# Attention scores in float32 on quarters of TensorE's rows, and a four-step FP4 rounding, in an eight-core decoder kernel

**Profiler page.** One profiled execution on the slowest core, in us unless ns is written; L12 is line 12 of the kernel. 1 busy time (PEld: TensorE's weight loads), 2 busy tenths in 40 slices (PEclk: granted clock), 3 DMA queues, 4 the chain that ended last, 5 costly groups with the idle time before them and its releaser, 6 DMA issues.

```text
span 189.9 us, 3373 instructions; the slowest of 8 cores (183.9 to 189.9 us)
## 1 busy us (share of the span) xinstructions
PE 146.7 (77%) x1080; PEld 107.3 (56%) x1080; DVE 141.3 (74%) x450; ACT 107.1 (56%) x280; POOL 77.6 (41%) x119
## 2 busy tenths in 40 slices
PE   0046899985976999999999999978764468765483
PEld 0035687673653567677776878757553235344372
DVE  3548879675796796985436607749999998999991
ACT  5465287687520057776795779999870263322211
POOL 8658518679020000001213402241633757788610
PEclk9999999999696699999999999999978586999969
DMA  5998004569779100000000000000000000000003
GB/s 71 205 224 290 0 0 156 116 165 299 190 181 240 23 7 12 5 7 3 0 3 0 2 0 3 0 0 2 0 3 0 0 0 0 2 0 0 0 3 112
DMA packets 14498, 11.04 MB, mean 58 GB/s; under 512 B 1616, under 2 KB 13680, under 8 KB 14480
## 3 DMA queue, kind: packets, MB, share of 16 engines
q1 hardware_dynamic: 14480, 10.82, 22.1%
HBM read 6.95 MB, written 3.74 MB: 56 GB/s over the span
## 4 chain that ended last, share of the span: by engine, by line
PE 41%; DVE 35%; DMA 8%; ACT 4%; POOL 4%; issue 4%; SPq 3%; DVEq 0%
DMA x<-in_x 5%; PE bank L662 4%; PE bank L643 4%; PE bank L707 4%; PE bank L647 4%; PE bank L622 4%; DVE nm L1002 4%; DVE wide L1077 3%; PE bank L626 3%; DVE n_st L255 3%; DMA q<-s_q 3%; POOL n_rs L271 2%; DVE q L323 2%; DVE k L333 2%; DVE q L329 2%
## 5 line engine op out<-in xcount | busy, mean ns | idle before, releaser
L271 POOL TENSOR_TENSOR n_rs<-n_ve,neg_half 128x2 f32<-128x2 f32 x28 | 20.1, 725 | 64.0 <-DVE n_ve L266 61.3
L1002 DVE TENSOR_REDUCE nm<-bank 128x4 f32<-128x480 f32 x32 | 19.9, 653 | 7.5 <-PE bank L626 6.5
L281 ACT ACTIVATE xn<-x,n_nb,n_rs 128x128 f32<-128x128 f32 x40 | 17.5, 489 | 12.4 <-DVE n_nb L275 12.4
L1325 ACT ACTIVATE probs<-bank 120x512 f32<-120x512 f32 x32 | 17.6, 600 | 8.4 <-PE bank L647 8.4
L622 PE MATMUL bank<-pen,identb 128*128 128x480 bf16 x32 | 14.3, 448 | 4.4 <-DVE nm L1002 2.8
L824 PE MATMUL bank<-guT,xT 128*128 128x352 f32 x32 | 13.3, 571 | 3.7 <-ACT xT L1237 3.7
L255 DVE BATCH_NORM_STATS2 n_st<-x 128x6 f32<-128x128 f32 x48 | 11.5, 281 | 5.1 <-DMA x<-in_x 4.8
L626 PE MATMUL bank<-k,q 96*128 96x240 bf16 x64 | 14.4, 314 | 0.0
L1237 ACT COPY xT<-bank 128x256 f32<-128x256 f32 x24 | 8.8, 376 | 7.7 <-PE bank L503 7.7
L958 DVE TENSOR_TENSOR x<-bank,x 128x256 f32<-128x256 f32 x12 | 5.1, 422 | 10.0 <-PE bank L512 6.3
L647 PE MATMUL bank<-q,k 100*128 100x128 bf16 x128 | 12.4, 218 | 0.0
(11 more groups left out here) (226 smaller groups left out, 434.9 us busy)
## 6 DMA issues: line engine op xcount, KB each, us to landing
k<-s_k SPq DMA_DIRECT2D x8, 192.0 KB
q<-s_q SPq DMA_DIRECT2D x4, 384.0 KB, 5.0
s_k<-k SPq DMA_DIRECT2D x2, 384.0 KB, 3.5
s_q<-q SPq DMA_DIRECT2D x4, 192.0 KB, 4.1
all_late<-in_all_late SPq DMA_DIRECT2D x1, 755.0 KB, 11.4
all_rows<-in_all_rows SPq DMA_DIRECT2D x1, 576.0 KB, 9.6
x<-in_x SPq DMA_DIRECT2D x4, 128.0 KB, 5.6
ctx<-in_ctxT SPq DMA_DIRECT2D x1, 512.0 KB, 10.8
```

Source lines behind the costliest of these rows:

```text
L271: pool.tensor_tensor(self.rs[:, g, :], self.ve[:, g, :], self.half[:], ALU.pow).then_inc(self.rstd_ready, 1)
L281: last = act.activation(out[:, b, :], x[:, b, :], ACT.Identity, bias=self.nb[:, g, b:b + 1], scale=self.rs[:, g, b:b + 1])
L1002: dve.tensor_reduce(nm[:, g, b, :, 2 * i:2 * i + 2].rearrange("p j s -> p s j"), banks.of["peak", u][:, 0:4 * LC].rearrange("p (s j k) -> ...
L1325: act.activation(probs[:, j % 2, 4 * i:4 * i + 4, :].rearrange("p h q -> p (h q)"), banks.of["score", u][0:LC, :], ACT.Exp, scale=float(HD ...
```

**Timings so far.**

- device time, median of 3 runs: 190.67 us (190.58 to 191.72)
- profiled execution, span of its slowest core: 189.9 us (eight cores: 183.9 to 189.9 us)
- PE busy: 146.7 us (77%)
- DVE busy: 141.3 us (74%)
- ACT busy: 107.1 us (56%)
- POOL busy: 77.6 us (41%)
- chain that ended last: PE 41%, DVE 35%, DMA 8%, ACT 4%, POOL 4%

**Computes.**

```python
x = x + ssm_block(layernorm(x))              # long convolution and gates
x = x + cross_attention(layernorm(x), ctx)   # 16 heads of 8
x = x + low_rank_ffn(layernorm(x))
x = x + self_attention(layernorm(x))
x = x + linear_attention(layernorm(x), ctx)
x = x + fp4_ffn(layernorm(x))                # below

def cross_attention(q, c):
    Q, K, V = heads(q @ w_q.T + b_q), heads(c @ w_k.T + b_k), heads(c @ w_v.T + b_v)
    scores = einsum('bhqd,bhkd->bhqk', Q, K) / sqrt(8)
    scores = where(mask == 0, -1e9, scores)
    return unheads(softmax(scores) @ V) @ w_o.T + b_o

def quant(x):                       # blocks of 16 along the last axis
    scale = max(max(abs(x_block)) / 6, 1e-12)
    idx = searchsorted([.25, .75, 1.25, 1.75, 2.5, 3.5, 5], abs(x_block / scale))
    return [0, .5, 1, 1.5, 2, 3, 4, 6][idx] * sign(x_block) * scale

def fp4_ffn(x):
    h = silu(quant(x) @ quant(w_gate).T) * (quant(x) @ quant(w_up).T)   # 128 -> 352
    return quant(h) @ quant(w_down).T                                   # 352 -> 128
```

**Modification.** Queries and keys stay in float32 and in SBUF. A head has 8 features, so 32 rows hold four heads. GpSimd makes, for each of the four positions of a head in its 32 rows, a copy of the keys (and of the queries) that is zero in all rows but that head's, by a multiplication with a 0/1 column. A product then takes a quarter of PE's rows (`tile_position`), four heads at a time side by side in the moving operand, and the four quarters go to four banks. The mask's penalty and the shifts stand together in a bf16 array `bias_pen` with four rooms, which DVE fills by copies and into whose rows 120 and 121 the shifts are placed, SBUF to SBUF, and a bf16 product with a constant `select` adds both. The bf16 splits, the zeroing of their rooms and the passage of queries, keys and shifts through DRAM are gone. In the FP4 rounding, ACT squares the scaled value into bf16; DVE adds a constant, the square and the value in one instruction, and takes constant and square away in a second one. Both are on DVE, for x, hidden values and weights; for hidden values the first of them writes to PSUM. The weights' scaling and unscaling move to GpSimd. The written orders of all engines and banks are new (not shown).

```diff
-MAGIC = 1.5 * 2 ** 22
-BELOW = 1.0 - 2.0 ** -24
+STEP0 = 85.0 * 2 ** 16
+SQUARED = math.sqrt(2.0 ** 22 / 6)
+SIXTH = (1.0 + 2.0 ** -23) / 6
...
+EARLY += [(n, 1) for n in ("bk", "ss_b", "bq")] + [("own_head", HPG), ("identb", P // 2), ("select", P // 2)]
...
-    def scaling(self, eng, i, x, a, dve):
-        eng.wait_ge(*dve.done(self.name, "scales", i))
-        eng.tensor_tensor(blocks(a), x, spread(self.rs[:, i], QB),
-                          ALU.mult).then_inc(self.scaled, 1)
-    def binades(self, dve, i, a, m):
-        dve.eng.wait_ge(self.scaled, i + 1)
-        dve.mark(dve.eng.tensor_scalar(m.bitcast(I32), a.bitcast(I32), 0x7F800000, None, ALU.bitwise_and),
-                 self.name, "binades", i)
-    def magics(self, dve, i, m):
-        dve.eng.wait_ge(*dve.done(self.name, "binades", i))
-        dve.mark(dve.eng.tensor_scalar(m, m, 1.0, MAGIC, ALU.max, ALU.mult), self.name, "magics", i)
-    def adding(self, dve, i, a, m):
-        dve.eng.wait_ge(*dve.done(self.name, "magics", i))
-        dve.mark(dve.eng.scalar_tensor_tensor(a, a, BELOW, m, ALU.mult, ALU.add), self.name, "added", i)
-    def taking(self, pool, i, a, m, dve):
-        pool.wait_ge(*dve.done(self.name, "added", i))
-        pool.tensor_tensor(a, a, m, ALU.subtract).then_inc(self.rounded, 1)
-    def taking_late(self, dve, i, a, m):
+        dve.mark(dve.eng.reciprocal(self.of(self.rs, i, x), self.of(self.sc, i, x)), self.name, "scales", i)
+    def scaling(self, pool, i, x, a, dve):
+        pool.wait_ge(*dve.done(self.name, "scales", i))
+        pool.tensor_tensor(blocks(a), x, spread(self.of(self.rs, i, x), QB), ALU.mult).then_inc(self.scaled, 1)
+    def squaring(self, act, i, a, m):
+        act.wait_ge(self.scaled, i + 1)
+        act.activation(m, a, ACT.Square, scale=SQUARED).then_inc(self.squared, 1)
+    def adding(self, dve, i, a, m, t):
+        dve.eng.wait_ge(self.squared, i + 1)
+        dve.mark(dve.eng.scalar_tensor_tensor(t, m, STEP0, a, ALU.add, ALU.add), self.name, "added", i)
+    def taking(self, dve, i, a, m, t):
         dve.eng.wait_ge(*dve.done(self.name, "added", i))
-        dve.mark(dve.eng.tensor_tensor(a, a, m, ALU.subtract), self.name, "rounded", i)
-    def unscaling(self, pool, i, a, out, rounded):
-        pool.wait_ge(*rounded)
-        pool.tensor_tensor(out, blocks(a), spread(self.sc[:, i], QB), ALU.mult).then_inc(self.ready, 1)
+        dve.eng.scalar_tensor_tensor(a, m, STEP0, t, ALU.add, ALU.subtract).then_inc(self.rounded, 1)
+    def unscaling(self, pool, i, a, out):
+        pool.wait_ge(self.rounded, i + 1)
+        pool.tensor_tensor(out, blocks(a), spread(self.of(self.sc, i, out), QB), ALU.mult).then_inc(self.ready, 1)
...
-            def peaks(g, b, i):
-                u = U * (GB * g + b) + i
-                out = banks.take(pe, "peak", u, (maxed, u + 1))
-                if u == 0:
+            def peaks(g, b):
+                j = GB * g + b
+                outs = [banks.take(pe, "peak", U * j + i, (maxed, U * j + i + 1)) for i in range(U)]
+                if j == 0:
                     pe.wait_ge(penT_ready, 1)
-                if b == 0 and i == 0:
-                    pe.wait_ge(q_placed, 16 * (g + 1))
-                    pe.wait_ge(k_placed, 48 * (g + 1))
-                pe.matmul(out[:, 0:4 * LC].rearrange("p (h k) -> p h k", h=4), identb[:],
-                          pen[:].unsqueeze(1).broadcast_to([P, 4, LC]), start=True, stop=False)
-                for t in range(2):
-                    pair = 2 * i + t
-                    last = pe.matmul(out[:, 2 * t * LC:2 * (t + 1) * LC].rearrange("p (h k) -> p h k", h=2),
-                                     q6[0:PR, g, pair, b * L:(b + 1) * L], k6[0:PR, g, pair, :, b * P:b * P + LC],
-                                     start=False, stop=(t == 1))
-                last.then_inc(ranked, 1)
+                if j % (B // 2) == 0:
+                    pe.wait_ge(k_ready, HPG * (j // (B // 2) + 1))
+                if b == 0:
+                    pe.wait_ge(qT_ready, g + 1)
+                for out in outs:
+                    pe.matmul(out[:, 0:HPG * LC].rearrange("p (h k) -> p h k", h=HPG), identb,
+                              pen[:].unsqueeze(1).broadcast_to([P, HPG, LC]), start=True, stop=False)
+                for i, out in enumerate(outs):
+                    at = slice(i * RG, (i + 1) * RG)
+                    pe.matmul(out[:, 0:HPG * LC].rearrange("p (h k) -> p h k", h=HPG), one[at, g, b * L:(b + 1) * L],
+                              k_own[at, :, j * P:j * P + LC], start=False, stop=True,
+                              tile_position=(i * RG, 0)).then_inc(ranked, 1)
...
-            def scores(g, b, i):
-                u = U * (GB * g + b) + i
-                out = banks.take(pe, "score", u, (exped, u + 1))
-                if b == 0 and i == 0:
-                    pe.wait_ge(n_placed, 16 * GB * (g + 1))
-                pe.matmul(out[:].rearrange("p (h q) -> p h q", h=4), identb[:],
-                          penT[:].unsqueeze(1).broadcast_to([P, 4, P]), start=True, stop=False)
-                for h in range(4 * i, 4 * i + 4):
-                    at = (h % 4) * P
-                    last = pe.matmul(out[:, at:at + P], k6[0:NR, g, h // 2, h % 2, b * P:(b + 1) * P],
-                                     q6[0:NR, g, h // 2, b * L:(b + 1) * L], start=False, stop=(h % 4 == 3))
-                last.then_inc(scored, 1)
+            def scores(g, b):
+                j = GB * g + b
+                outs = [banks.take(pe, "score", U * j + i, (exped, U * j + i + 1)) for i in range(U)]
+                if j == 0:
+                    pe.wait_ge(kT_ready, 2)
+                if b == 0:
+                    pe.wait_ge(q_ready, HPG * (g + 1))
+                pe.wait_ge(n_placed[j], 32)
+                for i, out in enumerate(outs):
+                    pe.matmul(out[:], select, bias_pen[:, j % ROOMS, HPG * i:HPG * (i + 1), :].rearrange("p h q -> p (h q)"),
+                              start=True, stop=False)
+                for i, out in enumerate(outs):
+                    at = slice(i * RG, (i + 1) * RG)
+                    pe.matmul(out[:].rearrange("p (h q) -> p h q", h=HPG), kT[at, j * P:(j + 1) * P],
+                              q_own[at, g % 2, :, b * L:(b + 1) * L], start=False, stop=True,
+                              tile_position=(i * RG, 0)).then_inc(scored, 1)
...
+            def pen_room(r):
+                dve.wait_ge(penT_ready, 1)
+                dve.tensor_copy(bias_pen[:, r], penT[:].unsqueeze(1).broadcast_to([P, NH, P])).then_inc(pen_spread, 1)
...
-                qh.adding(own, j, h_a(j), h_m(j))
-
+                qh.adding(own, j, h_a(j), h_m(j), banks.of[("gu", 0), j][:, 0:IN])
 
             def h_taking(g, b):
                 j = GB * g + b
-                qh.taking_late(own, j, h_a(j), h_m(j))
+                qh.taking(own, j, h_a(j), h_m(j), banks.of[("gu", 0), j][:, 0:IN])
 
             def h_unscaling(g, b):
                 j = GB * g + b
...
-            def key_left(i):
-                pool.wait_ge(k_high, i + 1)
-                if i > 0:
-                    pool.wait_ge(k_mid, i)
-                pool.tensor_tensor(k_rest[:], kT[:], k3[:, 0], ALU.subtract).then_inc(k_left, 1)
-            def key_low(i):
-                pool.wait_ge(k_mid, i + 1)
-                pool.tensor_tensor(k3[:, 2], k_rest[:], k3[:, 1], ALU.subtract).then_inc(k_low, 1)
-            def query_left(g):
-                pool.wait_ge(q_high, g + 1)
-                pool.tensor_tensor(two[:, g], one[:, g], q3[:, g % 2, 0], ALU.subtract).then_inc(q_left, 1)
-            def query_low(g):
-                pool.wait_ge(q_mid, g + 1)
-                pool.tensor_tensor(q3[:, g % 2, 2], two[:, g], q3[:, g % 2, 1], ALU.subtract).then_inc(q_low, 1)
+            def key_own(i, h):
+                pool.wait_ge(kT_ready, i + 1)
+                pool.tensor_scalar(k_own[:, h, i * H2:(i + 1) * H2], kT[:, i * H2:(i + 1) * H2],
+                                   w["own_head"][:, h:h + 1], None, ALU.mult).then_inc(k_ready, 1)
+            def query_own(g, h):
+                pool.wait_ge(qT_ready, g + 1)
+                if g >= 2:
+                    pool.wait_ge(scored, U * GB * (g - 1))
+                pool.tensor_scalar(q_own[:, g % 2, h], one[:, g], w["own_head"][:, h:h + 1], None,
+                                   ALU.mult).then_inc(q_ready, 1)
...
+            def place_shifts(g, b):
+                j = GB * g + b
                 sp.wait_ge(nT_ready, g + 1)
+                if j == 0:
+                    sp.wait_ge(pen_spread, ROOMS)
+                if j >= ROOMS:
+                    sp.wait_ge(scored, U * (j - ROOMS + 1))
+                for t in range(2):
+                    row = b * 2 * NH + t * NH
+                    sp.dma_start(bias_pen[LC + t:LC + t + 1, j % ROOMS], nT[row:row + NH, g]).then_inc(n_placed[j], 16)
...
```

(138 more changed lines are left out.)

364 lines of the change are left out of this document (137 added, 227 removed).

**Outcome.** Run time went up by 0.6%.

The changed kernel takes 191.62 us (median of 20 runs), beside 190.62 us for the kernel before (20 runs). The ratio is 1.006, with a 95% interval of 1.0034 to 1.0085: half a per cent slower, where 176.5 us was forecast. The profiled executions have spans of 189.6 us (after) and 189.9 us (before).

What follows compares the result with a forecast made beforehand. The prediction took the attention's end to be set first by a wait, then by PE, and the last block's by DVE. It summed 190.7 - 4 - 5 - 5 = 176.7 us and predicted 176.5 us, between 168 and 186 us.

Steps and rivals of the forecast that it cites:

- Start of the attention: From first normalisation's scale to first product: splits and DRAM passages go, copies and mask fills cost 3 us; net gain 4 us.
- Products: PE's attention products: four float32 quarters cost about 0.5 us per sequence and pass, not 0.85; with earlier interleaving, 5 us gained.
- the strongest way to no gain: Attention products: float32 row quarters do not run side by side, about 18 us more, ending near 200 us; no separate chance.
- My 2.0 us for this case: PE's float32 part per sequence and pass if row quarters do not run side by side, in place of 0.85 us.
- Interleaving the two passes: Attention: the two passes interleave earlier, capped by DVE's maxima and ACT's exponentials; counted within 5 us shared with cheaper products.
- Last block: Rounding in the last block: mask and constant steps leave DVE, subtractions join it; DVE saves 6.5 us, time 5 us.
- the added ACT step: Last block: an extra ACT step lengthens a single piece's chain, so 5 us counted from DVE's 6.5 us saving.

**Why the prediction was wrong.**

The forecast was 176.5 us, from three savings: 4 us at the start of the attention, 5 us in its products, 5 us in the last block. The kernel took 191.62 us against 190.62 us. One of the three terms was right, the other two were lost: the start of the attention gave nothing, and its products made it longer.

**The main cause.** By the median of the eight cores the last block got 5.4 us shorter, from the wait for the linear attention's last residual to the end (37.7 to 32.3 us), the attention got 7.8 us longer from its first product of the maxima to its last product of weights and values (first at 44.8 us in both kernels, last at 94.0 and 101.8 us), and its start did not move. With only the last block's new rounding and its order put into it, the kernel before took 183.08 us, and 183.78 us in a version whose weights have their sign turned to match; that is 6.4 to 6.5 us less than it took without them. The complete change took 191.62 us, so the new attention costs about 8 us. Two runs show what stands on its path. With the eight key copies on ACT instead of GpSimd the changed kernel took 186.15 us (5.8 us less). With queries and keys read as bf16 instead of float32, at the same instructions, it took 185.81 us (5.8 us less). With both it took 179.19 us (12.4 us less), so the two gains add up, as far as runs known to about 2 us can tell. Of the 7.8 us, the price of the float32 parts and their mask products makes about 4 us, and 2.7 us are other products that the new order runs in this stretch; at the start, the copies used up what taking the DRAM passage away had freed.

**Start of the attention: the wrong step was the price of the copies.** I took away the bf16 splits and the DRAM passage, put the first product of the maxima near 39 us, and charged only 3 us for the key copies and the filling of the mask rooms. The copies took GpSimd 13.4 us, 1.69 us each, seven of the eight in one block ahead of an addition for the first block's convolution. PE waited 6.2 us for that addition (the row below, of the changed kernel). In this idle stretch, at 32 us, its granted clock fell from 1.00 to 0.50, the lower of its two levels (1.2 GHz), and it was back at 1.00 at 46 us, so nearly all of PE's work from the end of the wait to the first product at 45.8 us ran at the lower one.

```profile
34.68 0.77 PE L539 MATMUL bank<-all_early,duo 128*128 128x128 f32 x2 [6.21 <-POOL duo L1407]
```

With the copies on ACT it came at 39.8 us, close to the 39 us that I had given it without the charge. So the copies cost 6 us of path where I had charged 3 us. How much of this is GpSimd's price and how much their place, in one block ahead of the addition, is open: no run moved them within GpSimd's order. The row for the price was in the profile of before:

```profile
L1485 POOL TENSOR_TENSOR k_rest<-kT,k 128x512 f32<-128x512 f32 x2 | 2.3, 1160 | 5.0 <-ACT k L1285 5.0
```

A two-input subtraction of the same 128x512 took GpSimd 1.16 us, and eight at that price are 9.3 us. Even that would have been too little. The Trainium skill (GPSIMD Engine Reference, Engine selection) says that two-input elementwise work is about twice as slow on GpSimd as on VectorE, and one-input work roughly at line rate. This trace differs: the multiplication of one input by a column, 1.57 us by the median, was slower than the two-input subtraction's 1.16 us; on 128x256 it took 0.92 us by the median, where a one-input step of DVE took 0.35 us in the kernel before. The mask rooms were no cost of this size: four fills of 0.81 us on DVE.

**Products: the wrong step was a count.** I took the price of the new products from the products of weights and values in the kernel before, read as 32 in 1.01 us, that is 0.032 us per 128 columns, and so 0.5 us for four float32 quarters. But each float32 product stands in the records as two instructions: the code makes 16 value products per sequence, not 32. Their true price was 0.063 us per 128 columns, which is 1.0 us for four quarters of 512 columns. The changed kernel measured 1.02 and 1.07 us. The bf16 work that it replaced took 4 x 0.21 = 0.85 us, so instead of saving 0.35 us each float32 part costs 0.2 us more, and the mask products in front of it took 0.91 us instead of four times 0.21 us. Over sixteen passes (eight sequences, two passes each) that is about 4 us more on PE, where I had counted 5 us less. That the length of these products is on the path is what the 5.8 us show that reading them as bf16 gave back.

The quarters do run side by side, so the strongest way to no gain that I named, float32 quarters one after another, is not what happened. A float32 product over 256 columns and all rows takes 0.43 us (31.33 to 31.76 us in the kernel before); four of 480 columns one after another would be 3.2 us by that rate, an estimate, and they took 1.02 us. My 2.0 us for this case carried the same wrong count. The Trainium skill (TensorEngine Tiling (Array Packing), Theoretical Speedup) gives up to four times for a contraction of 32 rows; by this estimate the trace bears out 3.2 of it. The Trainium skill also says (FP8 and Floating Point Precision, TensorE Precision Notes) that true float32 takes four passes through the array, and the trace agrees: 512 bf16 columns took 0.23 us (73.61 to 73.84 us in the kernel before), 256 float32 columns 0.43 us, 3.7 times as much per column.

**Most of the rest of the 7.8 us was a term that the forecast did not have.** The new written order of PE puts other work between the attention's products. The eight products that make the values from the context, each with its bias, took PE 0.34 us a pair, 2.7 us together. Before, they ran ahead of the first product of the maxima, from 38.0 to 41.9 us. Their group there, from the rows of 20 to 46 us (single durations, which overlap):

```profile
L603 PE MATMUL bank<-all_early,ctx 128*128 128x128 f32 x16 | 3.0, 302 | 0.0
```

In the changed kernel they run between 67.7 and 87.0 us, where PE is full. The first of them in its timeline:

```profile
67.71 0.23 PE L576 MATMUL bank<-b_parts,ones 128*128 128x128 bf16 x1
67.78 0.44 PE L577 MATMUL bank<-all_early,ctx 128*128 128x128 f32 x2
68.05 0.22 PE L576 MATMUL bank<-b_parts,ones 128*128 128x128 bf16 x1
```

No run moved them back, so what they cost in time is an estimate from these rows.

**Interleaving the two passes**, the first for the maxima and the second for the exponentials, was to bring part of the 5 us. It did begin the exponentials sooner, at 61.1 us in place of 69.8 us, but they ended at 99.8 us in place of 95.2 us, while PE carried more work through the same stretch.

**Last block: right.** I expected 6.5 us less on DVE and 5 us in time. The rounding steps on DVE fell from 19.8 to 12.0 us, and the block's stretch by 5.4 us; the rounding put alone into the kernel before, with its order, gave 6.4 to 6.5 us. No loss by the added ACT step can be seen in these.

**What stays open.** The written orders changed together with the attention, and no run changed them alone. The two runs that gave 12.4 us together do not acquit the order: products read as bf16 take 0.34 to 0.38 us per pass and sequence, less than the 0.85 us of the kernel before, so they give back more than float32 had cost. How much the value products would give in their old place, the copies behind the addition, or the interleaving with the old products, was not tried.

**What to carry to other kernels.**

Before reading a price per product off a group, count the products in the code and set them beside the records: a float32 one may stand there as two, and a rate that is off by two turned a loss of 4 us into a gain of 5 us. A transfer that is taken off the chain is worth only what the work that replaces it leaves over, and that work must be priced by the nearest row of its engine: eight copies of 128x512 on GpSimd (13.4 us) used up what the splits and the DRAM passage had cost, and they also held every later instruction of that engine's queue. Work that a new order moves into a stretch where the limiting engine is full has a price too: 2.7 us of value products went there. A time that is the slowest of eight cores should be read beside their median, which here moved by 3 us and not by 1 us. When a change has several parts, put the part that wins back alone: here the rounding with its order gives 3.5% by itself.

**What the runs showed of the hardware.**

- GpSimd's multiplication of one 128x512 float32 input by a column took 1.57 to 2.12 us (median 1.57), its two-input subtraction of the same size 1.16 us, ACT's copy with a column as scale 0.71 us.
- Four float32 products on quarters of the rows, 32x480 each, took 1.02 us; the same with bf16 operands read at a step of two elements took 0.34 to 0.38 us.
- Four bf16 products of 480 columns, each to a bank of its own, took 0.91 us when they stood ahead of products on quarters, and 0.21 us each when they alternated with products on 96 rows (46.07 to 46.28 us in the kernel before; two of 240 columns on 96 rows then took 0.20 us).
- In the changed kernel PE was idle from 28.5 to 34.7 us; its granted clock fell from 1.00 to 0.50 at 32 us and rose to 1.00 again at 46 us.
